# Decoder of six sub-blocks on eight cores: single-head attention in phases, gate softmax moved behind the first expert chunks

### What is the reference?

```python
# per core 4 of the 32 sequences of x (32, 64, 128); weights shared by all cores
x = ln(x + rope_attention(x))                  # one head
x = ln(x + cross_attention(x, ctx, mask))      # 16 heads of 8
# first FFN: single-head self-attention, then a dense mixture of 8 experts
q, k, v = x @ Wq + bq, x @ Wk + bk, x @ Wv + bv
a = softmax(q @ k.T / sqrt(128)) @ v @ Wo + bo
z = x + a
gates = softmax(z @ Wg + bg)                   # (.., 8)
y = sum_e gates[e] * (relu(z @ W1[e] + b1[e]) @ W2[e] + b2[e])   # hidden 512
x = ln(x + z + y)
x = ln(x + windowed_attention(x))              # 16 heads
x = ln(x + cross_attention2(x, ctx))           # 16 heads, two inner norms, gelu
x = ln(x + top2_mixture(x))                    # 8 experts, hidden 256, silu(gate) * up
```

### Which lines change?

`single(i, a)` is split into `single0` and `single1`. `single0` issues what the first attention issued before. In `single1`, the self-attention ahead of the first mixture, TensorE issues queries and keys of both tiles, then scores of both, then values of both (into bank b instead of a); VectorE takes the row maximum before it adds the value row, and adds the residual with the output bias (`xb`) behind the reciprocal. Fillers at `o1`, `w1` and `zT` are removed, and those at `v1` change from (4, 1) to (0, 3). ScalarE makes the fp16 copy of z before the fp32 copy. The products with the gate's weights come behind the first up chunk; row maximum, exponential and normalisation of the gates come behind chunks 2, 3 and 4 (`GATING`, `n == 3`).

The removed functions and `single0` are left out here, as are the lists of steps, which follow the new order.

```diff
--- before.py
+++ after.py
@@ -44,6 +44,7 @@
 HIDDEN = 6
 Y_RING = (2, 4)
 BIASES, BIASED = 8, 3
+GATING = {2: "max", 4: "gates", 5: "residuals"}
 LAG = 4
 EPS = 1e-5
 MHA_SCALE = float(HD) ** -0.5
@@ -101,8 +102,8 @@
 
 
 CLOCK = {"start": (5, 0), "x0T": (1, 1), "v0": (2, 2), "o0": (1, 1), "v2ctx": (3, 3), "xT": (1, 1), "m0.o": (0, 0),
-         "m1.o": (0, 0), "m2.o": (0, 8), "oT": (2, 0), "m2.oT": (2, 2), "m0.w": (1, 5), "m1.w": (1, 5), "v1": (4, 1), "o1": (1, 1), "w1": (1, 1),
-         "zT": (1, 1), "m2.w": (0, 4), "x6T": (1, 1), "y": (6, 4), "s": (0, 3)}
+         "m1.o": (0, 0), "m2.o": (0, 8), "oT": (2, 0), "m2.oT": (2, 2), "m0.w": (1, 5), "m1.w": (1, 5), "v1": (0, 3),
+         "m2.w": (0, 4), "x6T": (1, 1), "y": (6, 4), "s": (0, 3)}
 NORMS = [(0, "lb.var"), (0, "lb.a"), (1, "lb.stats"), (1, "lb.var"), (1, "lb.a"), (0, "lb"), (1, "lb"), (0, "l4.var"), (0, "l4.ve"), (1, "l4.ve")]
 NORM_CLOCK = 2
 
@@ -387,58 +388,75 @@
...
+            def single1(i):
+                pe.wait_ge(*act_did[i].after("x2T"))
+                project(at_bank("x", i, P), "1q", xT[:, i])
+                project(at_bank("c", i), "1k", xT[:, i]).then_inc(*pe_did[i].done("qk1"))
+                yield
+                pe.wait_ge(*act_did[i].after("q1"))
+                pe.wait_ge(*dve_did[i].after("k1"))
+                for b in range(PAIR):
+                    at = slice(b * SEQ, (b + 1) * SEQ)
+                    last = mm(at_bank("x", i, 3 * P, SEQ)[at], qT[:, i, at], kT[:, i, at], start=True, stop=True)
+                last.then_inc(*pe_did[i].done("s1"))
+                yield
+                for b in range(PAIR):
+                    last = mm(at_bank("b", i, b * D)[0:SEQ], xT[:, i, b * SEQ:(b + 1) * SEQ], weight("1v"), start=True, stop=True)
+                last.then_inc(*pe_did[i].done("v1"))
+                keep_clock("v1", i)
+                yield
+                pe.wait_ge(*act_did[i].after("p1"))
+                transpose(at_bank("a", i, 2 * P)[0:SEQ], p1[:, i]).then_inc(*pe_did[i].done("pT1"))
+                yield
+                pe.wait_ge(*act_did[i].after("pT1"))
+                pe.wait_ge(*dve_did[i].after("v1"))
+                for b in range(PAIR):
+                    at = slice(b * SEQ, (b + 1) * SEQ)
+                    last = mm(at_bank("x", i)[:, at], v1[:, i, b], p1T[:, i, at], start=True, stop=True)
+                last.then_inc(*pe_did[i].done("o1"))
+                yield
+                pe.wait_ge(*act_did[i].after("o1"))
+                project_tokens(at_bank("c", i), oT[:, i], "1o").then_inc(*pe_did[i].done("w1"))
                 yield
 
             def mha(i, m, normed):
@@ -554,11 +572,12 @@
                 transpose(at_bank("x", i), xs[:, i]).then_inc(*pe_did[i].done("x2T"))
                 keep_clock("xT", i)
                 yield
-                yield from single(i, 1)
+                yield from single1(i)
                 pe.wait_ge(*dve_did[i].after("z"))
                 transpose(at_bank("x", i), zs[:, i]).then_inc(*pe_did[i].done("zT"))
-                keep_clock("zT", i)
-                yield
+                yield
+
+            def gate_scores0(i):
                 pe.wait_ge(*act_did[i].after("zT"))
                 with_bias(at_bank("c", i, P, E), "gate")
                 mm(at_bank("c", i, P, E), xT[:, i], weight("gate 0"), start=False, stop=True).then_inc(*pe_did[i].done("g0"))
@@ -601,8 +620,8 @@
                 for i in range(TILES):
                     pe.wait_ge(*dve_did[i].after(("z16", "x16")[f]))
                 for n in range(total + LAG):
-                    if f and n == 1:
-                        lockstep(gate_scores)
+                    if n == 1:
+                        lockstep(gate_scores1 if f else gate_scores0)
                     if n < total:
                         if n >= RING:
 
@@ -744,9 +763,14 @@
                 yield from softmax(i, 1)
                 copied(i, "o1", oT[:, i], at_bank("x", i))
                 yield
+                act.wait_ge(*pe_did[i].after("zT"))
+                go(x16[:, 0, 0, i * P:(i + 1) * P], at_bank("x", i), ACT.Copy).then_inc(*act_did[i].done("z16"))
+                yield
+                act.wait_ge(*dve_did[i].after("z16"))
                 copied(i, "zT", xT[:, i], at_bank("x", i))
-                go(x16[:, 0, 0, i * P:(i + 1) * P], at_bank("x", i), ACT.Copy).then_inc(*act_did[i].done("z16"))
-                yield
+                yield
+
+            def gate_exp(i):
                 act.wait_ge(*dve_did[i].after("gnm"))
                 go(ge[:, i], at_bank("c", i, P, E), ACT.Exp, bias=sm[:, i, 1:2], accum_out=sm[:, i, 2:3]).then_inc(*act_did[i].done("g0"))
                 yield
@@ -783,6 +807,8 @@
                         go(h16[:, n % HIDDEN, 0], up_bank(n)[:, 0:TOKENS], ACT.Relu, bias=bias).then_inc(*hi_done.done(c))
                     else:
                         go(h32[:, n % HIDDEN], up_bank(n)[:, 0:TOKENS], ACT.Relu, bias=bias).then_inc(*h32_by_scalar.done(c))
+                    if n == 3:
+                        lockstep(gate_exp)
                     if n == BIASES:
                         lockstep(gate_biases)
 
@@ -849,31 +875,48 @@
...
+            def single1(i):
+                dve.wait_ge(*pe_did[i].after("qk1"))
+                v.tensor_scalar(kT[:, i], at_bank("c", i), col("1k"), None, ALU.add).then_inc(*dve_did[i].done("k1"))
+                yield
+                row_max(i, 1)
+                yield
+                dve.wait_ge(*pe_did[i].after("v1"))
+                add_row(i, "b", 1)
+                yield
+                one_over_sum(i, 1)
+                tt(zs[:, i], xs[:, i], row("1o"), ALU.add).then_inc(*dve_did[i].done("xb"))
+                yield
+
+            def add_row(i, x, a):
+
+                tt(v1[:, i], at_bank(x, i, 0, PAIR * D)[0:SEQ].rearrange("p (b d) -> p b d", b=PAIR), row(f"{a}v")[0:SEQ].unsqueeze(1).broadcast_to([SEQ, PAIR, D]),
                    ALU.add).then_inc(*dve_did[i].done(f"v{a}"))
-                if a:
-                    tt(zs[:, i], xs[:, i], row("1o"), ALU.add).then_inc(*dve_did[i].done("xb"))
-                yield
+
+            def row_max(i, a):
                 dve.wait_ge(*pe_did[i].after(f"s{a}"))
                 v.reduce_max(sm[:, i, 1:2], at_bank("x", i, 3 * P, SEQ), AX, negate=True).then_inc(*dve_did[i].done(f"nm{a}"))
-                yield
-                if a == 0:
-                    if i == 0:
-                        mask()
-                    yield from context(i)
+
+            def one_over_sum(i, a):
                 dve.wait_ge(*act_did[i].after(f"p{a}"))
                 v.reciprocal(sm[:, i, 3:4], sm[:, i, 2:3]).then_inc(*dve_did[i].done(f"rec{a}"))
                 dve.wait_ge(*dve_did[i].after(f"rec{a}"))
-                yield
 
             def mask():
 
@@ -961,6 +1004,8 @@
                 at = slice(i * P, (i + 1) * P)
                 tt(x16[:, 0, 1, at], at_bank("x", i), x16[:, 0, 0, at], ALU.subtract).then_inc(*dve_did[i].done("z16"))
                 yield
+
+            def gate_max(i):
                 dve.wait_ge(*pe_did[i].after("g0"))
                 v.reduce_max(sm[:, i, 1:2], at_bank("c", i, P, E), AX, negate=True).then_inc(*dve_did[i].done("gnm"))
                 yield
@@ -1007,8 +1052,8 @@
                 inner = D0
                 for n in range(E * D0 + LAG):
                     c = (0, n)
-                    if n == 3:
-                        lockstep(residuals)
+                    if n in GATING:
+                        lockstep({"max": gate_max, "gates": gates0, "residuals": residuals}[GATING[n]])
                     if c in h32_by_vector.value:
                         bias = cols[:, C_B1 + column(0, n):C_B1 + column(0, n) + 1]
                         dve.wait_ge(*hi_done.after(c))
@@ -1156,7 +1201,6 @@
             v.tensor_scalar(col("1q"), col("1q"), ONE_SCALE, None, ALU.mult).then_inc(rotated, 1)
             dve.wait_ge(rotated, 3)
             lockstep(before_mixture0)
-            lockstep(gates0)
             mixture0()
             lockstep(before_mixture1)
             mixture1()
```

More of the change, by code:

```diff
@@ L140, in tensor_steps @@
              + [f"m{m}.pT1a"] * in_quarters(i, 1) + [f"m{m}.pT1", f"m{m}.o", f"m{m}.oT", f"m{m}.w"] for m in range(3)}
-    second = ["x2T", "qk1", "v1", "s1", "pT1", "o1", "w1", "zT", "g0", "gT", "gb"]
+    second = ["x2T", "qk1", "s1", "v1", "pT1", "o1", "w1", "zT", "g0", "gT", "gb"]
     return first + heads[0] + second + heads[1] + heads[2] + ["x6T", "g1"]
@@ L149, in scalar_steps @@
     norm = {n: [f"{n}.ln", f"{n}.rstd"] for n in ("l0", "l1", "l2", "l3")}
-    second = ["x2T", "q1", "p1", "pT1", "o1", "zT", "z16", "g0", "gT"]
+    second = ["x2T", "q1", "p1", "pT1", "o1", "z16", "zT", "g0", "gT"]
     return (first + norm["l0"] + heads[0] + norm["l1"] + second + norm["l2"] + heads[1] + norm["l3"] + heads[2]
@@ L162, in vector_steps @@
              + [f"m{m}.den", f"m{m}.o"] + ["m2.oq"] * (m == 2) for m in range(3)}
```

(72 more changed lines are left out.)

### Where does the old version spend its time?

How to read it: one execution, slowest core, us unless ns; L and a number is a source line. 1 busy time by engine, 2 the same in 40 slices (tenths; PEclk the granted TensorE clock), 3 DMA queues, 4 the chain that set the end, 5 groups by cost and what they waited for, 6 DMA issues and landing times.

```text
span 133.1 us, 2996 instructions; the slowest of 8 cores (130.3 to 133.1 us)
## 1 busy us (share of the span) xinstructions
PE 118.2 (89%) x1091; PEld 84.3 (63%) x1091; DVE 81.7 (61%) x265; ACT 60.4 (45%) x175; POOL 49.4 (37%) x77
## 2 busy tenths in 40 slices
PE   6099998999997989999999899999897989999950
PEld 1077744467465768999995557654672538999940
DVE  0044596496572654456555577546978855989583
ACT  3011324395525567466652667464962424433300
POOL 7003490306999264344459992000012330000002
PEclk9999999999999999999999999999999999999999
DMA  3999999999999981000000000000000000000001
GB/s 76 211 277 322 323 268 260 303 240 161 174 177 307 345 273 52 0 5 0 0 0 0 5 0 0 5 0 5 0 5 0 0 0 0 5 0 0 0 7 39
DMA packets 3967, 12.79 MB, mean 96 GB/s; under 512 B 488, under 2 KB 1904, under 8 KB 3056
## 3 DMA queue, kind: packets, MB, share of 16 engines
q1 hardware_dynamic: 1744, 8.16, 19.2%
q0 software_dynamic: 1632, 2.62, 12.9%
q10 hardware_dynamic: 576, 1.81, 4.6%
HBM read 15.09 MB, written 0.13 MB: 114 GB/s over the span
## 4 chain that ended last, share of the span: by engine, by line
PE 71%; DVE 12%; ACT 6%; DMA 4%; issue 3%; POOL 2%; POOLq 0%; ACTq 0%
PE bank_x L639 8%; PE bank_a L371 5%; PE bank_c L361 5%; DMA head<-in_head 4%; PE bank_a L471 4%; PE bank_b L515 4%; PE bank_a L587 3%; PE bank_c L639 3%; PE bank_a L364 3%; PE bank_b L364 2%; PE bank_b L365 2%; PE bank_b L366 2%; PE bank_a L398 2%; PE bank_a L366 2%; PE bank_a L365 2%
## 5 line engine op out<-in xcount | busy, mean ns | idle before, releaser
L1174 POOL TENSOR_TENSOR wmix<-wmix 128x512 f16<-128x512 f32 (+1 forms) x24 | 23.1, 999 | 10.0 <-DMA wmix<-in_wmix 10.0
L371 PE MATMUL bank_a<-idle 128*128 128x512 f16 x82 | 25.4, 401 | 1.2 <-DVE idle L1146 1.2
L1183 POOL TENSOR_TENSOR rstd<-ve,half 128x1 f32<-128x1 f32 x8 | 4.6, 571 | 45.4 <-DVE ve L831 45.3
L1189 POOL TENSOR_TENSOR h<-h 128x256 f16<-128x256 f32 x16 | 10.9, 679 | 14.9 <-DVE h L1017 14.8
L639 PE MATMUL bank_x<-wmix,h 128*128 128x128 f32 x96 | 14.7, 276 | 0.0
L1017 DVE TENSOR_SCALAR h<-bank_a,head 128x256 f32<-128x256 f32 x16 | 7.7, 484 | 8.5 <-ACT h L783 8.5
L639 PEld LDWEIGHTS bank_x<-wmix,h 128*128 128x128 f32 x96 | 12.6, 192 | 0.2
L371 PEld LDWEIGHTS bank_a<-idle 128*128 128x128 f16 x82 | 8.6, 110 | 6.4 <-issue 1.4
L364 PE MATMUL bank_a<-x,wmix 128*128 128x256 f16 x32 | 8.7, 273 | 0.7 <-DVE x L1139 0.5
L783 ACT ACTIVATE h<-bank_a,head 128x256 f16<-128x256 f32 x16 | 7.6, 476 | 3.9 <-PE bank_a L366 3.9
L785 ACT ACTIVATE h<-bank_b,head 128x256 f32<-128x256 f32 x16 | 7.6, 476 | 3.8 <-PE bank_b L366 3.7
(11 more groups left out here) (222 smaller groups left out, 284.0 us busy)
## 6 DMA issues: line engine op xcount, KB each, us to landing
wmix<-in_wmix SPq DMA_DIRECT2D x7, 1024.0 KB, 14.7
wmix<-in_wmix POOLq DMA_DIRECT2D x4, 512.0 KB, 20.9
watt<-in_watt ACTq DMA_DIRECT2D x1, 900.0 KB, 14.9
watt<-in_watt ACTq DMA_DIRECT2D x1, 584.0 KB, 9.7
wmix<-in_wmix POOLq DMA_DIRECT2D x2, 256.0 KB, 20.4
head<-in_head SPq DMA_DIRECT2D x1, 285.5 KB, 5.9
watt<-in_watt ACTq DMA_DIRECT2D x1, 256.0 KB, 6.1
watt<-in_watt SPq DMA_DIRECT2D x1, 256.0 KB, 8.9
```

The lines of the kernel that those rows point to most:

```text
L371: mm(banks[x][i][:], idle[:, 0:P], idle[:], start=True, stop=True)
L1174: g.tensor_tensor(wmix[:, 1, at], wmix32[:, at], wmix[:, 0, at], ALU.subtract).then_inc(*wmix_lo.done(n))
L1189: g.tensor_tensor(h16[:, n % HIDDEN, 1], h32[:, n % HIDDEN], h16[:, n % HIDDEN, 0], ALU.subtract).then_inc(*lo_done.done(c))
```

### How fast was the old version?

| | |
|---|---|
| median of 3 runs (range) | 135.34 us (135.26 to 136.63) |
| the profiled execution: its time, its span | 134.87 us, 133.1 us |
| spans of the eight cores | 130.3 to 133.1 us |
| TensorE busy | 118.2 us (89%), 1091 matmuls |
| VectorE busy | 81.7 us (61%) |
| ScalarE busy | 60.4 us (45%) |
| GpSimd busy | 49.4 us (37%) |
| fillers (line 371) | 82 matmuls, 25.4 us busy |
| chain that ended last | TensorE 71%, VectorE 12%, ScalarE 6%, DMA 4% |

### What was expected?

A chain of small waits across TensorE, VectorE and ScalarE ahead of a busy TensorE was taken as the bound. Gains of 0.8, 1.2, 0.2 and 0.1 us, less 0.2, took 135.3 to 133.2 us, range 132.3 to 134.5.

### What happened to the run time?

Slower: a run takes 0.66% more time than it did.

The changed kernel takes 136.06 us (median of 20 runs, 134.49 to 137.69) against 135.25 us for the kernel before, timed beside it (20 runs): a ratio of 1.0066, 95% interval 1.0039 to 1.0092. It is 0.7% slower. The ratio leaves out runs in which one die ran longer at a lower clock or that lay over 1.5% above the fastest (ten of the 20 here), while the medians are of all runs.

What follows compares the result with a forecast made beforehand.

Steps and rivals of the forecast that it cites:

- the sum of 2.1 us: From the second attention's last layer norm to the first expert chunks: 2.3 us gained, about 0.2 given back, 2.1 net.
- the strongest way to lose: At the mixture's start, without fillers, half clock for some 7 us costs 3.5 us: 136.7 us; slower by over 1%: 0.08.
- from there to the mixture: After the last transpose of z: fp16 copies ahead of fp32 ones save 0.2 of a 0.28 us copy.
- The first term: Ahead of the first softmax: its transpose comes at 39.9 us instead of 40.69, 0.8 us gained.
- The middle term: Softmax's transpose to last transpose of z: five filler pieces, 1.3 us in all, of which 1.2 gained.
- The addition of the output bias: Ahead of the first softmax: these VectorE additions, 0.88 us, leave the chain of waits.
- The gate work: At the first chunks: gate softmax costs VectorE's first chunk only 0.1 us; moved, its competition gives back about 0.2.
- an earlier start: In the mixture: TensorE is busy 20.95 of 21.00 us, so starting earlier should end it earlier by as much.
- The floor by GpSimd: At the first chunks: weight splits end at 44.07 us, just under the first low part wanted at about 44.9.

### Why was the prediction wrong?

**The main cause.** 133.2 us were forecast and 136.06 measured, 0.7% slower where 1.5% faster was forecast. The main cause is TensorE's clock. The change takes out fillers (matmuls whose result nobody reads), and without them the granted clock falls from 1.00 to 0.50 (2.4 to 1.2 GHz) shortly before or at the mixture's start on many cores, for about seven microseconds on the slowest. With the six fillers behind the attention output, the output projection and the transpose of z put back and nothing else changed, the kernel took 133.68 us, 1.2% under the kernel before, and in its four runs all eight cores kept a mean clock of 0.98 or more. Without them, in ten runs of eight cores each, 38 of the 80 means lay under 0.975, and in all ten runs the slowest core was one of them. Since the metric is the slowest of eight cores, half of the records is enough to spoil every run.

**The step that failed.** It was the clock, which the sum of 2.1 us puts at nothing: its fall was named as the strongest way to lose, priced at 7 us at half clock and 136.7 us, but slower by over 1% got a chance of 0.08, with nothing beside it but the clock of 1.00 in the stretches of the profile before. That reading was of a kernel that had the fillers; it says nothing of one without them. The price was about right. On the slowest core the clock was halved from about 42.7 to 49.4 us, and from the first low part of z (the fp16 remainder of the attention's output) to the norm behind the mixture it took 31.0 us, where a core of the same execution at full clock took 28.2: 2.8 us.

**What brings the clock down.** Two cores of one execution, with the same instructions 0.3 us apart, came out at a granted clock of 0.50 and of 1.00 from 44 to 48 us; whole windows stand at one or the other. The Trainium skill, "TensorE: Matmul & The Clock Gate", Part 1, says that the gate set by how busy TensorE has lately been has two states, half and full clock, and that the point of a change varies, as the monitor does not start with the kernel; the trace agrees. On the slowest core the fall came at 42.66 us, while TensorE worked at small fp32 products and transposes of z. The wait of 0.74 us ahead of the first up product, the longest near it, began only then, and between 36 us and the fall no wait was longer than 0.25 us. The same page of the Trainium skill, in "Why this matters for your kernels", warns of long idle gaps between bursts of matmuls; here there was no long one, and the measurement decides.

**The gain was there, and smaller than forecast.** 2.1 us net were forecast for the shorter attention. From the second tile's layer norm to the first up product the slowest core of before took 10.1 us (35.46 to 45.57), and the changed kernel 8.3 (35.15 to 43.45, and 35.43 to 43.73 at full clock): 1.8 us. By terms: to the softmax's transpose 1.0 (0.8 forecast), from there to the second transpose of z 0.6 (1.2 forecast), from there to the mixture 0.2 (0.2 forecast). The first term came out larger, as both value products and three fillers took 0.84 and 0.75 us of the chain ahead of that transpose, where 1.2 and 0.66 were put. The middle term was mis-sized: the forecast took nearly the whole time of the fillers in the chain as gain. With the six back, the same stretch takes 8.9 us, so they are worth 0.6 us and not 1.2. That the rest of their time covers waits for copies on ScalarE and VectorE that remain is likely, but no run shows it by itself. Other cores gained less: core 7 of before took only 9.55 us, so that 1.25 is the gain against it.

**The addition of the output bias.** The forecast took 0.88 us for this VectorE addition from one core's chain. The same instruction took from 0.27 to 1.27 us over the cores of the profiled execution of the kernel before, so the term was that core's, not the kernel's. It left the path ahead of the softmax, as forecast.

**The gate work.** For moving the gate softmax behind the first chunks, nearly neutral was forecast. The kernel before with the gate work alone moved took 135.37 us against 135.25, ratio 0.9984 (0.9939 to 1.0029). It agrees; a few tenths of a microsecond either way stay open.

**The mixture.** The forecast let an earlier start pass undiminished to the end. At full clock it does: 28.2 us from the low part of z to the norm behind the mixture before, after, and with the fillers back, on cores that start late.

**The floor by GpSimd.** The forecast named a floor: GpSimd can make a low part of a chunk only when its weight splits have ended. On a core that starts late it did not bind, as forecast. A core that starts early gains less: core 2 of the changed kernel made its first low part of z at 40.0 us, but GpSimd's first low part of a chunk came at 43.9, and the mixture's stretch took 29.5 us at full clock instead of 28.2. Such cores do not set the time.

**What stays open.** Which of the six fillers are needed. Three in the one gap ahead of the mixture did not do: the kernel took 136.00 us, 14 of the 48 means of a core were under 0.975, and one core fell while those fillers ran. The kernel before without its fillers at these three steps, order kept, took 135.82 us (median of ten runs); in its profiled run the slowest core fell to half clock from 43.8 to 50.6 us, so taking the fillers out is enough for a fall. But it was rarer there, 4 of 40 means against 38 of 80, so that another part of the change makes it more frequent: the new order, the emptied gap or the other fillers that were moved. Which of these does it, and why one core falls and its neighbour not, was not tried.

### What carries over to other kernels?

Fillers in a chain are not to be priced by what the chain of waits shows for them alone: here they were worth half of it, and taking them out can halve the clock of the stage behind, which costs more. Give the clock's fall a chance that fits the edit, not the clock seen with the fillers in place, and read the granted clock of all cores, as one low core of eight sets the time. In a reordering, change the order first with the fillers kept, and take them out one by one afterwards.

### What was not expected of the hardware?

- The clock of one core fell with no idle stretch of TensorE longer than 0.25 us in the 6 us ahead of it. In the window from 41 to 42 us of the kernel with three fillers in the gap TensorE was busy 1.00 us and 0.88 us in the one ahead, and the clock still went to 0.55.
- Two cores with the same instructions at nearly the same time got 0.50 and 1.00 from 44 to 48 us: 24 and 47 matmuls started.
- One VectorE addition of two fp32 tiles of 128x128 from SBUF took 0.27 to 1.27 us over eight cores of one execution, 0.29 to 1.06 us after the change, while GpSimd was splitting weights. Whether GpSimd is what slows it was not tried.
